# Sparse attention-like product plus fp8 product: three buffers of parts, made six tiles ahead, with GpSimd's work in turns

**Profile.** The page is one execution under the profiler, slowest core; times in us unless marked ns, Lnnn a source line. Parts: engine busy times, 40 slices in busy tenths (PEclk is TensorE's granted clock), DMA queues, the critical chain, the costliest instruction groups (busy, mean ns, idle before and its releaser), DMA issues.

```text
span 302.0 us, 6791 instructions
## 1 busy us (share of the span) xinstructions
PE 236.6 (78%) x2745; PEld 162.5 (54%) x2745; DVE 218.9 (72%) x237; ACT 203.9 (68%) x241; POOL 195.8 (65%) x120
## 2 busy tenths in 40 slices
PE   0058799952194995999798897988989879898894
PEld 0058688842181472846556475563755637556371
DVE  4889989999979999949395746657466474664743
ACT  1099979999993925884676865858658576685220
POOL 2000899999995996546767498774766747667420
PEclk9999999996576899799999999999999999999999
DMA  7999999999998058598983947749477494774923
GB/s 289 417 411 408 409 409 407 406 385 409 234 199 229 0 143 214 119 249 221 239 204 113 264 72 210 172 113 258 106 194 174 115 252 96 206 170 114 257 94 139
DMA packets 83937, 68.84 MB, mean 228 GB/s; under 512 B 69697, under 2 KB 71489, under 8 KB 83905
## 3 DMA queue, kind: packets, MB, share of 16 engines
q1 hardware_dynamic: 83904, 68.40, 77.4%
HBM read 34.83 MB, written 16.78 MB: 171 GB/s over the span
## 4 chain that ended last, share of the span: by engine, by line
POOL 26%; issue 25%; DVE 8%; PE 7%; DMA 2%; ACT 1%; SPq 1%; POOLq 0%; DVEq 0%; ACTq 0%
POOL home L556 16%; POOL wq_nat L587 9%; PE psT L1196 2%; PE psY L1181 2%; DMA home<-home 2%; PE psZ L1181 2%; DVE x_all L982 1%; DVE maxsq L854 1%; PE psF L1196 1%; DVE x_all L987 1%; DVE wq_nat L1002 1%; DVE squares L1012 1%; DVE psY L972 1%; POOL rs L540 1%; SPq L420 1%
## 5 line engine op out<-in xcount | busy, mean ns | idle before, releaser
L587 POOL TENSOR_TENSOR wq_nat<-home 128x1024 fp8e5<-128x1024 f16 x28 | 59.6, 2129 | 54.1 <-DMA home<-home 51.4
L556 POOL TENSOR_TENSOR home<-home 128x1024 f16<-128x1024 f32 x32 | 67.7, 2133 | 3.2 <-ACT home L740 2.5
L1181 PE MATMUL psY<-split,home 64*128 64x200 f16 (+4 forms) x960 | 40.1, 232 | 25.4 <-DMA home<-home 22.5
L1196 PE MATMUL psT<-wqT,wq_nat 128*128 128x512 f16 x256 | 59.0, 384 | 0.0
L1196 PE MATMUL psF<-wqT,wq_nat 128*128 128x512 f16 x256 | 57.9, 379 | 0.4 <-DVE psF L994 0.4
L1181 PEld LDWEIGHTS psY<-split,home 64*128 64x128 f16 x960 | 37.2, 96 | 32.6 <-issue 32.6
L982 DVE TENSOR_TENSOR x_all<-psY,x_all 128x1024 f32<-128x1024 f32 x16 | 19.6, 1223 | 34.9 <-ACT psY L760 34.9
L1196 PEld LDWEIGHTS psF<-wqT,wq_nat 128*128 128x128 fp8e5 x256 | 25.0, 98 | 30.9 <-issue 0.9
L760 ACT ACTIVATE psY<-psY,sc 128x1024 f32<-128x1024 f32 x14 | 15.2, 1088 | 38.0 <-PE psY L1181 38.0
L854 DVE TENSOR_REDUCE maxsq<-squares 128x1 f32<-128x1024 f32 x32 | 38.2, 1211 | 2.4 <-ACT squares L643 2.3
L1181 PE MATMUL psZ<-split,home 64*128 64x200 f16 (+4 forms) x960 | 39.5, 229 | 0.0
(11 more groups left out here) (109 smaller groups left out, 339.3 us busy)
## 6 DMA issues: line engine op xcount, KB each, us to landing
x_all<-in_L_attn_x_dram SPq DMA_DIRECT2D x32, 512.0 KB, 14.0
out_dram<-x_all SPq DMA_DIRECT2D x31, 512.0 KB, 3.4
x_all<-in_L_attn_w_dram SPq DMA_DIRECT2D x16, 512.0 KB, 15.4
x_all<-in_L_ffn_weight_dram SPq DMA_DIRECT2D x8, 512.0 KB, 6.3
squares<-_L_attn_sparse_mask_dram SPq DMA_DIRECT2D x2, 414.0 KB, 4.3
biases<-_L_attn_sparse_mask_dram SPq DMA_DIRECT2D x6, 132.0 KB, 10.7
squares<-_L_attn_sparse_mask_dram SPq DMA_DIRECT2D x2, 350.0 KB, 3.6
squares<-_L_attn_sparse_mask_dram SPq DMA_DIRECT2D x2, 286.0 KB, 3.4
```

The lines of the kernel that those rows point to most:

```text
L556: nc.gpsimd.tensor_tensor(hl[:, q % 2, D:2 * D], xs[:, q % 2, :], hl[:, q % 2, 0:D], ALU.subtract).then_inc(xl_ready, 1)
L587: nc.gpsimd.tensor_tensor(quantised(q % XQ_RING), hlT[:, q % HLT_RING, 0:D], hlT[:, q % HLT_RING, D:2 * D], ALU.add, saturate=False)\
L1181: ins = nc.tensor.matmul(ps_y[q % 2][:, lo:hi], hlT[rows, q % HLT_RING, part + P * b:part + P * b + P], A[rows, at:at + hi - lo], start=be ...
L1196: ins = nc.tensor.matmul(ps_f[q % 2][:, HALF * h:HALF * h + HALF], quantised(q % XQ_RING)[:, P * k:P * k + P], wqT[:, k, HALF * h:HALF * h ...
```

**Old kernel.**

| | us |
|---|---|
| median of 3 runs | 306.27 (304.77 to 306.64) |
| the profiled execution | 303.77 |
| its span, first to last instruction | 302.0 |
| TensorE busy in the span (matmuls) | 236.6, 78% |
| VectorE busy | 218.9, 72% |
| ScalarE busy | 203.9, 68% |
| GpSimd busy | 195.8, 65% |
| mean granted clock of TensorE | 0.954 of full |

**Reference program.**

```
xn  = layernorm(x)                          # no gain, no bias
A   = (w1 @ w2.T) * sparse_mask             # 1024 x 1024, non-zero in a band
y   = gelu(xn @ A.T + b2)                   # exact gelu
wq  = e4m3(clip(weight * ws)), ws = 448 / max|weight|
xq  = e5m2(clip(xn * xs)),     xs = 57344 / max|xn|     # over all rows
f   = (xq @ wq.T) / xs / ws + bias
out = x + y + f
```

**Modification.**

- hl has three buffers (HL_RING), two in the old place and one new (hl2); the separate buffer of the scaled b2 (b2_seed) is dropped, and b2_bc is scaled in place after its last use by add_b2.
- AHEAD is 6: in turn a, ScalarE normalises and rounds tiles a+6 and a+7, the first ahead of the seeds of the next pair and the second behind them.
- GpSimd takes low(a+6), quantise(a+4), low(a+7), quantise(a+5) in a turn; low(4) and low(5) come ahead of the loop. The deviations stay at the end of turns 0 and 10.
- SyncE issues both transposes of a pair (a+4, a+5) ahead of store(a), then one piece of the mask, then store(a+1).
- VectorE counts one piece of the mask in a pair, from the pair of tile 2 to that of tile 18; the check of the counts moves from turn 12 to turn 20. Its work on the first tiles is put in a new order: both add_gelu, add_product(0), sum_parts(2), seed_f(2), add_product(1), seed_f(3), sum_parts(3).
- The general branch loads b2 anew (not shown).

```diff
--- before.py
+++ after.py
@@ -51,13 +51,13 @@
 SG = 4
 NT = 32
-AHEAD = 4
+AHEAD = 6
 FIRST = 4
 KEEP_WARM = (6, 8)
 RANGES = [(0, 4), (4, 8), (8, 20), (20, 32)]
 PAIRS = range(0, NT, 2)
-SPREAD_AT = 12
+SPREAD_AT = 20
@@ -75,7 +75,7 @@
     return KIND[:t + 1].count(kind)
-WQ_RING, SQ_RING, XQ_RING, HLT_RING = 4, 3, 4, 4
+WQ_RING, SQ_RING, XQ_RING, HL_RING, HLT_RING = 4, 3, 4, 3, 4
@@ -132,15 +132,14 @@
         home = sb("home", [P, KB, D], F32)
         w2T = home
         xs = home[:, 0:2, :]
-        hl = home[:, 2:4, :].bitcast(F16)
         hlT = home[:, 4:8, :].bitcast(F16)
         split = sb("split", [P, 4, D], F16)
         Ah = split[:, 0:2, :].rearrange("p a d -> p (a d)")[:, 0:BAND]
         Al = split[:, 2:4, :].rearrange("p a d -> p (a d)")[:, 0:BAND]
-
-        b2_seed = sb("b2_seed", [P, D], F32)
+        hl2 = sb("hl2", [P, 2 * D], F16)
+        hl = [home[:, 2, :].bitcast(F16), home[:, 3, :].bitcast(F16), hl2]
@@ -417,7 +416,7 @@
                         wait_xq(sp, q - HLT_RING)
                     elif q > HLT_RING:
                         sp.wait_ge(xT_ready, q - HLT_RING)
-                sp.dma_start(hlT[:, q % HLT_RING, :].rearrange("p (k r) -> p k r", r=P), hl[:, q % 2, :],
+                sp.dma_start(hlT[:, q % HLT_RING, :].rearrange("p (k r) -> p k r", r=P), hl[q % HL_RING][:, :],
                              transpose=True).then_inc(hlT_loaded[q % HLT_RING], 16)
             def store(q):
@@ -457,17 +456,14 @@
                 load_mask(b)
             for a in PAIRS:
                 b = a + 1
+                for q in (a + HLT_RING, b + HLT_RING):
+                    if q < NT:
+                        transpose_parts(q)
                 store(a)
-                if a + AHEAD < NT:
-                    transpose_parts(a + AHEAD)
+                if 3 <= a // 2 + 2 <= KB:
+                    load_mask(a // 2 + 2)
                 if b < NT - 1:
                     store(b)
-                if b + AHEAD < NT:
-                    transpose_parts(b + AHEAD)
-                if b + 2 <= KB:
-                    load_mask(b + 2)
-                if b + 3 <= KB:
-                    load_mask(b + 3)
                 if a == SPREAD_AT:
                     sp.wait_ge(off_ready, 1)
                     sp.dma_start(off_row[:, :], off_cnt).then_inc(off_loaded, 16)
...
@@ -553,16 +550,16 @@
             def low(q):
                 wait_xs(pool, q)
-                nc.gpsimd.tensor_tensor(hl[:, q % 2, D:2 * D], xs[:, q % 2, :], hl[:, q % 2, 0:D],
+                nc.gpsimd.tensor_tensor(hl[q % HL_RING][:, D:2 * D], xs[:, q % 2, :], hl[q % HL_RING][:, 0:D],
                                         ALU.subtract).then_inc(xl_ready, 1)
             def parts(q):
                 x_q = x_all[:, SLOT[q], :]
-                if q < 2:
+                if q < HL_RING:
                     pool.wait_ge(a_step, KB)
                 else:
-                    wait_hlT(pool, q - 2)
-                nc.gpsimd.tensor_scalar(hl[:, q % 2, 0:D], x_q, rs[:, q:q + 1], nb[:, q:q + 1],
+                    wait_hlT(pool, q - HL_RING)
+                nc.gpsimd.tensor_scalar(hl[q % HL_RING][:, 0:D], x_q, rs[:, q:q + 1], nb[:, q:q + 1],
                                         ALU.mult, ALU.add).then_inc(first_high, 1)
                 if q == 2:
                     pool.wait_ge(x0_transposed, 1)
@@ -606,14 +603,19 @@
             pool.wait_ge(f_scale, 1)
             pool.wait_ge(bias_added, 2)
             nc.gpsimd.tensor_scalar(bias_bc, bias_bc, f_inv, None, ALU.mult).then_inc(bias_scaled, 1)
+
+            def low_scaled(q):
+                pool.wait_ge(xh_ready, q - FIRST + 1)
+                low(q)
+
+            low_scaled(4)
+            low_scaled(5)
             for a in PAIRS:
-                for q in (a + 2, a + 3):
-                    if FIRST <= q < NT:
-                        quantise(q)
-                for q in (a + AHEAD, a + AHEAD + 1):
-                    if q < NT:
-                        pool.wait_ge(xh_ready, q - FIRST + 1)
-                        low(q)
+                for q in (a, a + 1):
+                    if q + AHEAD < NT:
+                        low_scaled(q + AHEAD)
+                    if q + FIRST < NT:
+                        quantise(q + FIRST)
                 if a in (0, 10):
                     deviations(2 + a // 10)
                     quantiser(2 + a // 10)
@@ -736,8 +738,8 @@
             def high(q):
                 wait_xs(act, q)
-                wait_hlT(act, q - 2)
-                act.activation(hl[:, q % 2, 0:D], xs[:, q % 2, :], ACT.Copy).then_inc(xh_ready, 1)
+                wait_hlT(act, q - HL_RING)
+                act.activation(hl[q % HL_RING][:, 0:D], xs[:, q % 2, :], ACT.Copy).then_inc(xh_ready, 1)
             def quantise(q):
@@ -763,22 +765,31 @@
                 act.wait_ge(u_ready, q - 1)
                 act.wait_ge(b2_scaled, 1)
-                act.activation(ps_y[q % 2][:, :], b2_seed[:, :], ACT.Copy).then_inc(y_seeded, 1)
+                act.activation(ps_y[q % 2][:, :], b2_bc, ACT.Copy).then_inc(y_seeded, 1)
             quantise(0)
             quantise(1)
+            gelu(0)
+            gelu(1)
+            normalise(4)
+            high(4)
+            quantise(2)
+            normalise(5)
+            high(5)
+            quantise(3)
             for a in PAIRS:
-                gelu(a)
-                gelu(a + 1)
+                if a > 0:
+                    gelu(a)
+                    gelu(a + 1)
+                if a + AHEAD < NT:
+                    normalise(a + AHEAD)
+                    high(a + AHEAD)
                 for q in (a + 2, a + 3):
                     if FIRST <= q < NT:
                         seed_y(q)
-                for q in (a, a + 1):
-                    if q + AHEAD < NT:
-                        normalise(q + AHEAD)
-                        high(q + AHEAD)
-                    if a == 0:
-                        quantise(q + 2)
+                if a + 1 + AHEAD < NT:
+                    normalise(a + 1 + AHEAD)
+                    high(a + 1 + AHEAD)
             with when_mask_leaves_band(act):
                 with act.Fori(0, KB) as j:
@@ -1024,39 +1035,42 @@
             nc.vector.tensor_scalar(f_inv, x_mul, ws, XSCALE, ALU.mult, ALU.mult).then_inc(f_scale, 1)
             then(nc.vector.tensor_scalar(b2_mul, a_mul, x_mul, XSCALE, ALU.mult, ALU.mult))
             add_b2(1)
+            add_gelu(0)
+            add_gelu(1)
+            dve.wait_ge(f_done, 1)
+            add_product(0)
             sum_parts(2)
-            for a in PAIRS:
+            seed_f(2)
+            dve.wait_ge(f_done, 2)
+            add_product(1)
+            seed_f(3)
+            sum_parts(3)
+            for a in range(2, NT, 2):
                 b = a + 1
-                if 0 < a < FIRST:
+                if a < FIRST:
                     add_b2(a)
                     add_b2(b)
-                if 1 < b and b - 1 <= KB:
-                    count_mask(b - 1)
+                    dve.wait_ge(t1_ready, FIRST)
+                    nc.vector.tensor_scalar(b2_bc, b2_bc, b2_mul, None, ALU.mult).then_inc(b2_scaled, 1)
                 add_gelu(a)
                 add_gelu(b)
-                if a == 0:
-                    count_mask(0)
                 dve.wait_ge(f_done, a + 1)
                 if b < NT - 1:
                     add_product(a)
-                    if b < NT - 1:
-                        seed_f(a + 2)
-                    if a == 0:
-                        nc.vector.tensor_scalar(b2_seed[:, :], b2_bc, b2_mul, None, ALU.mult).then_inc(b2_scaled, 1)
-                        sum_parts(3)
-                        count_mask(1)
-                    if b > 1 and b <= KB:
-                        count_mask(b)
+                    seed_f(a + 2)
+                    if a // 2 - 1 <= KB:
+                        count_mask(a // 2 - 1)
+                    if a // 2 - 1 == KB:
+                        dve.wait_ge(mask_counted, KB + 1)
+                        nc.vector.tensor_reduce(off_cnt, cnt[:, :], AX_X, ALU.add).then_inc(off_ready, 1)
+                    if a == SPREAD_AT + 2:
+                        dve.wait_ge(off_loaded, 16)
+                        then(nc.vector.tensor_reduce(off_any[0:1, :], off_row[:, :], AX_X, ALU.add))
+                        nc.vector.tensor_scalar(flag[0:1, :], off_any[0:1, :], 0.5, None, ALU.is_gt)\
+                            .then_inc(flag_ready, 1)
                     dve.wait_ge(f_done, b + 1)
                     add_product(b)
                     seed_f(b + 2)
-                if b == KB + 1:
-                    dve.wait_ge(mask_counted, KB + 1)
-                    nc.vector.tensor_reduce(off_cnt, cnt[:, :], AX_X, ALU.add).then_inc(off_ready, 1)
-                if a == SPREAD_AT + 2:
-                    dve.wait_ge(off_loaded, 16)
-                    then(nc.vector.tensor_reduce(off_any[0:1, :], off_row[:, :], AX_X, ALU.add))
```

(4 more changed lines are left out.)

**Estimate beforehand.** A ring through GpSimd, SyncE's queue and DMA was taken to bound the pairs, TensorE next. Span 302.0 - 17.6 (pairs) + 10.7 (start) = 295.1 us; with 1.77 and 2.50 a median of 299.4, range 293 to 306.

**Effect.** The edit saved 2.4% of the run time.

The changed kernel takes **298.62 us** (median of 4, 298.20 to 298.65) against 306.07 (median of 4, 304.77 to 306.64) in the same comparison: 0.9759 of the time before, with a 95% interval of 0.9726 to 0.9792. The forecast was 299.4 with a range of 293 to 306. The profiled execution took 298.59 us with a span of 296.8, and this time it lies within 0.03 us of the median: the 2.50 us that I added because the profiled execution of before lay under its median had no counterpart.

What follows compares the result with a forecast made beforehand.

Steps and rivals of the forecast that it cites:

- the 2.50 us: Added to the profiled execution's forecast of 296.9 us, since the median before lay 2.50 us above its profiled execution.
- Pairs: 13 tile pairs from tile 4 to tile 30 become TensorE-bound, 11.27 us each instead of 12.62: 17.6 us less.
- Start: Sparse product of tiles 4 and 5 starts at 131.8 instead of 121.13; the next dense product comes 10.7 us later.
- the wait that the prediction named: At the start, ScalarE's normalise(8), ahead of the seeds, waits for GpSimd's deviations and quantisers, behind four operations, until 125.9.
- the cold sparse product: After some 14 us idle, TensorE's sparse product of tiles 4 and 5 takes 5.64 us instead of 4.19, at most 8.38.
- The bounded cost: sum_parts(2) and (3) on VectorE beside GpSimd at the start may wait 0 to 4.3 us together; 1.4 taken.
- The step that failed: In the pairs, GpSimd's changed order means nothing it does waits for a transpose asked for in the same turn.
- the stores behind the transposes gate nothing: In SyncE's queue both transposes come right after the sparse product; the stores after them hold nothing up.
- the ring: A pair before goes round GpSimd, SyncE's queue and the DMA; GpSimd stands still some 4 us each turn.
- A: Rival: the start costs nothing, sparse product of tiles 4 and 5 near 121, span 288.7; 0.10 with what lies between.
- B: Rival: ScalarE's seeds slip behind a waiting high or normalise of a+6; pairs stay 12.55 us, median 316.1; chance 0.12.
- the cover that I named against it: Against B: transposes that high(a+6) and high(a+7) need were asked for a pair, or 5 us, earlier.

Runs made afterwards that it cites:

- e4: The changed kernel without the last of eight blocks of each dense product: 285.88 us in one execution, pairs 0.86 us shorter.
- e1: The changed kernel with GpSimd making the deviations and quantiser of tiles 8 to 19 ahead of its loop: 290.09 us.
- e2: The changed kernel with ScalarE's seeds put ahead of normalise and high of a+6, GpSimd left alone: 289.53 us.
- e8: The kernel before with nothing but both transposes put ahead of the stores in SyncE's queue: 288.88 us.
- e9: The kernel before with both transposes ahead of the stores and one mask piece a pair, loaded and counted later: 285.98 us.
- e6: The changed kernel with SyncE's order of before, a store ahead of each transpose: 315.42 us.
- e5: The changed kernel with GpSimd's deviations, quantisers and first low parts and sums ahead of the loop, and ScalarE's first turns reordered: 288.53 us.
- e10: The changed kernel with a store ahead of each transpose and high(a+7) moved behind the next turn's gelus: 307.44 us.

**Why the prediction was right.**

**The number** came from two terms, and both held. Pairs: forecast 11.27 us each, measured 11.21, with TensorE never waiting (e4 shows it as the bound): 0.8 us better over 13 pairs. Start: the sparse product of tiles 4 and 5 forecast at 131.8, measured at 132.99, by the wait that the prediction named (e1, e2).

**What was mis-sized.** The span came out at 296.8, not 295.1:
- +1.3: the second stage begins later, 99.65 against 98.33. This is not the change: the last product of the stage before starts at 94.92 in the execution of before, at 96.23 in that of the changed kernel, and at 96.32 and 95.93 in e8 and e9, whose order up to there is that of before. One profiled execution was a little early. Without it the sparse product starts at 131.7.
- +1.2: the cold sparse product took 6.86 us, not 5.64. The granted clock was 0.50 until 138 here, and until 124 after the short hole of before, whose product began at 121.13.
- -0.8: the pairs.

Against that stand the 2.50 us for the median, which did not recur. The median of 298.62 is as near to 299.4 as it is by luck: these two nearly cancel.

**The bounded cost.** Of 0 to 4.3 us for sum_parts beside GpSimd I took one wait of 1.4. One came, on sum_parts(3), of 1.9; sum_parts(2) came first and GpSimd's low(4) took 2.75 instead of 2.13. The rule of the Trainium skill, page "SBUF — State Buffer", section "Who interferes with whom" (the one that starts second waits out the first), gives 112.02 + 1.22 = 113.24 for the end of sum_parts(3), measured 113.10; and 106.41 + 2.13 = 108.54 for low(4), measured 108.41. It did not hold for sum_parts(2): that started at 105.19, while GpSimd's bias scaling, which reads SBUF too, is shown until 105.69, and took its usual 1.22.

**The step that failed** is the reason given for the short pairs, though not their length. The prediction put them down to the changed order on GpSimd ("nothing that it does in a pair waits for a transpose asked for in the same turn"), listed SyncE's queue as one more thing that fits, and said that the stores behind the transposes gate nothing, without asking what the stores ahead of them had cost. The sentence on GpSimd is also wrong by the word: SyncE asks for the transposes of a+4 and a+5 in the same turn in which GpSimd sums them. They land in time in the changed kernel (one wait of 3.2 us from 165 us on), and not in e6 (47.5 us). e6 and e8 settle it from both sides: with the six tiles ahead and the old queue the pairs are 12.67 us in the mean and the kernel is slower than before; with the old order and the new queue they are 11.31. In the ring of the earlier trace rows, taking away 1.6 of the 1.80 us that the second transpose cost was enough: the ring falls under TensorE's time. By the runs, the change is then SyncE's order, worth some 16 us (e8), and a rest that gives 8 to 10 of them back (0.9759 against 0.9483, medians 9.7 apart): its dense product of tile 4 starts at 139.85, against 128.37 in e8. What the rest loses is the late start: with that mended (e1, e2, e5) the changed kernel takes 288.5 to 290.1, about what e8 takes without it. Within that rest the third buffer is worth 2 to 3 us and GpSimd's turns nothing; one piece of the mask in a pair is worth 3 to 4 on top of e8.

**The rivals.** A did not come about: the start was late, as forecast. The two orders that it would have needed are e1 and e2, at 290.09 and 289.53 for its 288.7. B did not come about either, but its kind of wait is real once the queue is as before (e6, at 315.42 for its 316.1; e10); the cover that I named against it (transposes asked for 5 us earlier) holds only because they no longer stand behind stores.

Left open: why transposes in e6 and e10 also take longer from their issue to landing. That they are asked for late is shown; whether the rest is due to transfers still under way in front of them or to the traffic of the stores is not.

**What to carry to other kernels.**

When a chain goes round through an engine, a DMA queue and back, price what stands ahead of each transfer in its queue before rebuilding the order of the engines: here moving two instructions past a store did more than the whole rebuild. An order that runs further ahead lengthens what each in-order engine does before its first urgent result, so walk the first turns one by one, and ask of each instruction that may wait what is queued behind it. A forecast that lands can still credit the wrong part; one run with that part undone, and one with it alone, tell.

**What the runs showed of the hardware.**

- After a hole in TensorE, with the clock granted at 0.50 at first where it was read (before, after), the sparse product (4.19 us warm) took 5.6 to 5.8 us after 2.95 of idle time, 6.51 after 4.10, 5.93 after 5.27, 6.81 after 6.83, 6.05 after 12.74, 6.86 after 14.37, and 4.2 after 1.76 to 1.79. The hole of 15.04 us in e6 cost less (6.09) than one of 3.90 there (6.56), so in these rows the price of a cold product, 1.5 to 2.8 us in the runs, does not follow the length of the hole.
- Transposes that share their queue and time with stores landed 5.7 to 6.1 us after their issue in the median (e6, e10), and up to 7.9 in the chain; with both ahead of the stores it was 4.3 to 4.9 in all the runs. Before the change it was 5.0.
- Issuing a transpose keeps SyncE's queue for 1.7 to 4.7 us in the rows above, a store that stands alone 0.35 to 0.43; in e8 two transposes hold it for 4.52, two stores for 1.35.
